# Attention kernel: the products for the softmax denominator go between the key tiles, and the exponentials take three banks each

## What was changed

Each group of three key tiles now carries one group of denominator products behind its values (D in ORDER). In groups 2 to 5 it is that of a direct tile (8, 11, 14, 17); in groups 0 and 1 that of the two running sums of the chunk before, for which the sums have two buffers. Only the last of the ten chunks of an image ends with its own sums' products. The reciprocal of a chunk moves behind the fourth addition of the next one. TensorE runs six score blocks ahead, in runs of six, and every exponential covers three banks. VectorE adds the 14 tiles that are not direct, the last of which is tile 16; the taps and the copy still follow the additions.

```diff
--- before.py
+++ after.py
@@ -448,13 +448,15 @@
         BANKS = 6
         RING = 6
         TILES = NT * HG
-        SIZES = (1, 2, 3)
-        AHEAD = 7
-        ORDER = "SSSSSPSSSSSSSPP"
-        DIRECT = 4
+        SIZES = (3,)
+        AHEAD = 6
+        ORDER = "SSSSSSPPSSSSSSPD"
+        GROUPS = NT // ORDER.count("P")
+        DIRECT = (8, 11, 14, 17)
         ACCS = 2
-        ADDED = NT - DIRECT
-        ADDS = ADDED - ACCS
+        ADDED = [kt for kt in range(NT) if kt not in DIRECT]
+        ADDS = len(ADDED) - ACCS
+        RECIPROCAL_AT = 4
         TAPS = 9
         PART = 384
         PARTS_OF_KEYS = N // PART
@@ -471,13 +473,14 @@
         op_end = op_first[1:] + [TILES]
 
         def adds_until_free(kt):
-            return kt + 1 if kt < ACCS else kt - ACCS + 1
+            at = ADDED.index(kt)
+            return at + 1 if at < ACCS else at - ACCS + 1
 
         k_sb = [k_first, sb("ak", [P, HG, N], F32R)]
         v_sb = [v_first, sb("av", [P, NT, P])]
         q_sb = [q_first, sb("aq", [P, HG, QW], F32R)]
         probs = sb("aprobs", [P, RING * HG, QW])
-        sums = sb("asums", [P, ACCS, HG, QW])
+        sums = sb("asums", [P, 2, ACCS, HG, QW])
         mx = sb("amx", [P, KEY_UNITS, HG * BLOCKS])
         top = sb("atop", [P, HG * BLOCKS])
         diag = sb("adiag", [P, HG, QW])
@@ -639,18 +642,26 @@
                                                        top[0:rows, h * BLOCKS + j:h * BLOCKS + j + 1], None, ALU.mult)
                 last.then_inc(diag_done, 1)
 
-            def add_probs(b, cb, kt):
+            def add_probs(b, cb, at):
                 w, n = where(cb)[3], b * CPB + cb
-                slot, acc = kt % RING * HG, kt % ACCS
+                kt, acc = ADDED[at], at % ACCS
+                total = sums[:, cb % 2, acc, :, 0:w]
+                slot = kt % RING * HG
                 dve.wait_ge(exp_done, 3 + n * OPS + op_of[kt * HG + HG - 1] + 1)
-                if kt < 2 * ACCS:
+                if at < 2 * ACCS:
+                    start = ADDED[at - ACCS] % RING * HG
+                    first = probs[:, start:start + HG, 0:w]
                     dve.wait_ge(den_mm, 1 + n)
-                    start = (kt - ACCS) % RING * HG
-                    first = probs[:, start:start + HG, 0:w]
                 else:
-                    dve.wait_ge(add_done, 1 + ADDS + n * ADDS + kt - 2 * ACCS + 1)
-                    first = sums[:, acc, :, 0:w]
-                nc.vector.tensor_tensor(sums[:, acc, :, 0:w], first, probs[:, slot:slot + HG, 0:w], ALU.add).then_inc(add_done, 1)
+                    first = total
+                    dve.wait_ge(add_done, 1 + ADDS + n * ADDS + at - 2 * ACCS + 1)
+                nc.vector.tensor_tensor(total, first, probs[:, slot:slot + HG, 0:w], ALU.add).then_inc(add_done, 1)
+
+            def invert(b, cb):
+                w, n = where(cb)[3], b * CPB + cb
+                dve.wait_ge(den_mm, 2 + n + 1)
+                dve.wait_ge(scaled, 1 + n)
+                nc.vector.reciprocal(rden[:, 0:w], ps_d[:, 0:w]).then_inc(den_done, 1)
 
             def convolve(b, cb, step):
                 g, c, i, w = where(cb)
@@ -675,8 +686,10 @@
                 n = b * CPB + cb
                 if shifted:
                     take_maxima(b, cb)
-                for kt in range(ACCS, ADDED):
-                    add_probs(b, cb, kt)
+                for at in range(ACCS, len(ADDED)):
+                    add_probs(b, cb, at)
+                    if cb and at == ACCS + RECIPROCAL_AT - 1:
+                        invert(b, cb - 1)
                 for step in range(6):
                     convolve(b, cb, step)
                 dve.wait_ge(pv_done, 7 + (n + 1) * NT)
@@ -684,9 +697,8 @@
                 nc.vector.tensor_copy(o_sb[:, i, 0:w], ps_o[:, 0:w]).then_inc(raw_done, 1)
                 for step in range(6, TAPS):
                     convolve(b, cb, step)
-                dve.wait_ge(den_mm, 1 + n + 1)
-                dve.wait_ge(scaled, 1 + n)
-                nc.vector.reciprocal(rden[:, 0:w], ps_d[:, 0:w]).then_inc(den_done, 1)
+                if cb == CPB - 1:
+                    invert(b, cb)
 
             def attend(shifted):
                 with dve.Fori(0, B) as b:
@@ -708,15 +720,12 @@
                 for o in ops:
                     t, end = op_first[o], op_end[o]
                     for kt in sorted({t // HG, (end - 1) // HG}):
-                        if kt >= RING:
-                            act.wait_ge(pv_done, 7 + n * NT + kt - RING + 1)
-                            act.wait_ge(add_done, 1 + ADDS + n * ADDS + adds_until_free(kt - RING))
+                        act.wait_ge(pv_done, 7 + n * NT + kt - RING + 1)
+                        old, before = (kt - RING, 0) if kt >= RING else (kt + NT - RING, 1)
+                        if old in DIRECT:
+                            act.wait_ge(direct_mm, 1 + len(DIRECT) + (n - before) * len(DIRECT) + DIRECT.index(old) + 1)
                         else:
-                            act.wait_ge(pv_done, 7 + n * NT + kt - RING + 1)
-                            if kt + NT - RING < ADDED:
-                                act.wait_ge(add_done, 1 + n * ADDS + adds_until_free(kt + NT - RING))
-                            else:
-                                act.wait_ge(direct_mm, 1 + n)
+                            act.wait_ge(add_done, 1 + ADDS + (n - before) * ADDS + adds_until_free(old))
                     act.wait_ge(score_mm, 1 + n * OPS + o + 1)
                     slot = t % (RING * HG)
                     nc.scalar.activation(probs[:, slot:slot + end - t, 0:w], ps_s[:, t % BANKS:t % BANKS + end - t, 0:w], ACT.Exp,
@@ -728,8 +737,10 @@
 
         @block.tensor
         def _(pe):
-            for counter in (max_mm, score_mm, direct_mm, den_mm):
+            for counter in (max_mm, score_mm):
                 pe.sem_inc(counter, 1)
+            pe.sem_inc(den_mm, 2)
+            pe.sem_inc(direct_mm, 1 + len(DIRECT))
             pe.sem_inc(pv_done, 7)
             pe.wait_ge(consts_set, 3)
 
@@ -779,20 +790,33 @@
                                             probs[:, kt % RING * HG + h, 0:w], start=(kt == 0), stop=(kt == NT - 1))
                 last.then_inc(pv_done, 1)
 
-            def denominators(b, cb):
+            def direct(b, cb, kt):
                 w, n = where(cb)[3], b * CPB + cb
-                pe.wait_ge(den_done, 1 + n)
-                for kt in range(ADDED, NT):
-                    for h in range(HG):
-                        last = nc.tensor.matmul(ps_d[h * HD:(h + 1) * HD, 0:w], ones[:], probs[:, kt % RING * HG + h, 0:w],
-                                                start=(kt == ADDED), stop=False)
+                if kt == DIRECT[0]:
+                    pe.wait_ge(den_done, 1 + n)
+                for h in range(HG):
+                    last = nc.tensor.matmul(ps_d[h * HD:(h + 1) * HD, 0:w], ones[:], probs[:, kt % RING * HG + h, 0:w],
+                                            start=(kt == DIRECT[0]), stop=False)
                 last.then_inc(direct_mm, 1)
-                pe.wait_ge(add_done, 1 + ADDS + (n + 1) * ADDS)
-                for a in range(ACCS):
-                    for h in range(HG):
-                        last = nc.tensor.matmul(ps_d[h * HD:(h + 1) * HD, 0:w], ones[:], sums[:, a, h, 0:w],
-                                                start=False, stop=(a == ACCS - 1))
-                last.then_inc(den_mm, 1)
+
+            def summed(b, cb, acc):
+                w, n = where(cb)[3], b * CPB + cb
+                pe.wait_ge(add_done, 1 + ADDS + n * ADDS + ADDS - ACCS + acc + 1)
+                for h in range(HG):
+                    last = nc.tensor.matmul(ps_d[h * HD:(h + 1) * HD, 0:w], ones[:], sums[:, cb % 2, acc, h, 0:w],
+                                            start=False, stop=(acc == ACCS - 1))
+                if acc == ACCS - 1:
+                    last.then_inc(den_mm, 1)
+
+            def denominators(b, cb, group):
+                kt = (group + 1) * (NT // GROUPS) - 1
+                if kt in DIRECT:
+                    direct(b, cb, kt)
+                elif cb:
+                    summed(b, cb - 1, group)
+                if group == GROUPS - 1 and cb == CPB - 1:
+                    for acc in range(ACCS):
+                        summed(b, cb, acc)
 
             def wait_inputs(b, cb):
                 g, c, i, w = where(cb)
@@ -802,11 +826,14 @@
 
             def chunk(b, cb, following):
                 t, kt = AHEAD, 0
-                for _ in range(NT // ORDER.count("P")):
+                for group in range(GROUPS):
                     for what in ORDER:
                         if what == "P":
                             values(b, cb, kt)
                             kt += 1
+                            continue
+                        if what == "D":
+                            denominators(b, cb, group)
                             continue
                         if t < TILES:
```

(3 more changed lines are left out.)

## The computation

```python
...
def _L0_conv_ref(x, w_qk, b_qk, w_v, b_v, w_pe, b_pe, w_proj, b_proj):
    qk = _conv1x1(x, w_qk, b_qk).reshape(B, h, 2 * d, N)      # B=4, h=8, d=32, N=48*48=2304
    v4 = _conv1x1(x, w_v, b_v)
    pe = _dwconv3x3(v4, w_pe, b_pe)
    v = v4.reshape(B, h, d, N)
    q, k = (qk[:, :, :d, :], qk[:, :, d:, :])
    attn = jnp.einsum('bhdi,bhdj->bhij', q, k) * SCALE
    attn = jax.nn.softmax(attn, axis=-1)
    out = jnp.einsum('bhdj,bhij->bhdi', v, attn)
    out = out.reshape(B, C, H, W)
    return _conv1x1(out + pe, w_proj, b_proj)

x = x + _L0_conv_ref(_gn(x), ...)               # the change acts in this attention
t = _to_tokens(x)
t = t + _L1_attn_ref(_ln_t(t), ...)             # attention within a window of 24 keys
t = t + _L1_ffn_ref(_ln_t(t), ...)              # eight experts, one for each token
x = _from_tokens(t, x)
```

## Where the time went without the edit

| what | value |
|---|---|
| median of three runs | 3351.98 us |
| profiled execution: its own time, and its span | 3348.45 us, 3346.6 us |
| busy share of the span: TensorE, VectorE, ScalarE | 86%, 70%, 50% |
| in this stage, 1168 to 1500 us (332 us): TensorE, VectorE, ScalarE busy | 331.98, 300.24, 261.09 us |
| granted TensorE clock in that stretch | 1.00 of full speed |
| VectorE, 480 queries: first filter tap, copy of the output, reciprocal (mean) | 0.53, 0.66, 3.16 us |

### Its profile

How to read it: one execution, slowest core, us unless ns; L and a number is a source line. 1 busy time by engine, 2 the same in 40 slices (tenths; PEclk the granted TensorE clock), 3 DMA queues, 4 the chain that set the end, 5 groups by cost and what they waited for, 6 DMA issues and landing times. The chain is left out here.

```text
span 3346.6 us, 55570 instructions
## 1 busy us (share of the span) xinstructions
PE 2877.7 (86%) x17883; PEld 1819.2 (54%) x17883; DVE 2330.7 (70%) x3141; ACT 1659.7 (50%) x2333; POOL 479.0 (14%) x315
## 2 busy tenths in 40 slices
PE   6876899999999999999999899788680599999973
PEld 5766444444444444444444376555580488888872
DVE  5663699888999899998989744433560466667753
ACT  3443688777788777777778522222220111221222
POOL 1222111111111011111111101000206100000016
PEclk9998899999999999999999999876655799999985
DMA  5668341422323142332311166543502322222216
GB/s 174 219 218 229 96 100 37 94 52 63 86 64 88 38 94 56 68 85 64 79 37 38 55 212 226 182 123 121 212 8 89 102 63 65 73 63 63 74 55 197
DMA packets 223000, 339.63 MB, mean 101 GB/s; under 512 B 22112, under 2 KB 203936, under 8 KB 217504
## 3 DMA queue, kind: packets, MB, share of 16 engines
q1 hardware_dynamic: 193184, 289.27, 31.1%
q10 hardware_dynamic: 22656, 28.32, 2.4%
q0 software_dynamic: 6912, 18.88, 1.7%
HBM read 199.18 MB, written 137.23 MB: 101 GB/s over the span
## 5 line engine op out<-in xcount | busy, mean ns | idle before, releaser
L722 ACT ACTIVATE aprobs<-ass 128x960 f32<-128x960 f32 (+5 forms) x1440 | 1223.2, 955 | 338.5 <-PE ass L764 338.5
L653 DVE TENSOR_TENSOR asums<-asums,aprobs 128x1920 f32<-128x1920 f32 (+1 forms) x400 | 831.5, 2150 | 0.0
L1869 ACT ACTIVATE erelu<-eph,eb 128x480 f32<-128x480 f32 x192 | 127.2, 662 | 607.3 <-PE eph L1954 572.1
L778 PE MATMUL aso<-aprobs,v_first 128*32 128x480 f32 (+1 forms) x2880 | 328.2, 558 | 0.0
L778 PE MATMUL aso<-aprobs,av 128*32 128x480 f32 (+1 forms) x2880 | 328.1, 558 | 0.0
L1967 PE MATMUL epy<-ew,ehid 128*120 128x256 f32 x2304 | 287.1, 286 | 12.2 <-DVE ey L1913 11.9
L598 POOL TENSOR_TENSOR ao<-ao,arden 128x480 f32<-128x480 f32 (+1 forms) x40 | 100.9, 2521 | 1342.3 <-DVE arden L689 1342.3
L1967 PEld LDWEIGHTS epy<-ew,ehid 128*120 128x120 f32 x2304 | 281.3, 188 | 14.3 <-DVE ey L1913 13.4
L1954 PE MATMUL eph<-ext,ew 128*128 128x480 f32 x1152 | 256.6, 381 | 10.0 <-DVE ew L1883 6.2
L764 PE MATMUL ass<-q_first,k_first 128*128 128x480 f32 (+1 forms) x864 | 227.9, 395 | 17.6 <-issue 13.4
L1954 PEld LDWEIGHTS eph<-ext,ew 128*128 128x128 f32 x1152 | 216.2, 189 | 43.7 <-issue 10.3
(11 more groups left out here) (194 smaller groups left out, 3592.3 us busy)
## 6 DMA issues: line engine op xcount, KB each, us to landing
ew_in<-w SPq DMA_DIRECT2D x16, 1024.0 KB, 8.3
slots<-gzeros SPq DMA_DIRECT2D x18, 640.0 KB, 8.0
ex<-slots SPq DMA_DIRECT2D x24, 480.0 KB, 6.1
results<-ey SPq DMA_DIRECT2D x24, 480.0 KB, 4.0
cx<-x SPq DMA_DIRECT2D x4, 2304.0 KB, 8.7
v_tok<-cvt SPq DMA_DIRECT2D x24, 384.0 KB, 2.5
qh<-chi SPq DMA_DIRECT2D x24, 384.0 KB, 2.5
kh<-chi SPq DMA_DIRECT2D x24, 384.0 KB, 3.1
```

The lines of the kernel that those rows point to most:

```text
L653: nc.vector.tensor_tensor(sums[:, acc, :, 0:w], first, probs[:, slot:slot + HG, 0:w], ALU.add).then_inc(add_done, 1)
L722: nc.scalar.activation(probs[:, slot:slot + end - t, 0:w], ps_s[:, t % BANKS:t % BANKS + end - t, 0:w], ACT.Exp, scale=SCALE).then_inc(exp ...
L778: last = nc.tensor.matmul(ps_o[h * HD:(h + 1) * HD, 0:w], v_sb[g][:, kt, h * HD:(h + 1) * HD], probs[:, kt % RING * HG + h, 0:w], start=(k ...
L1869: nc.scalar.activation(relu[:, f % 2], ps_h[f % 4][:, 0:RW], ACT.Relu, bias=b1_sb[:, e, f:f + 1]).then_inc(relu_done, 1)
```

## Expected

TensorE was taken to bound the stage, with no work removed: 36 turn stalls of 1.5 us less 40 chunk gains of 0.8 gave +22 us at most, taken as +16: 3368 us, range 3320 to 3400.

## On the chip

New time over old: 1.0111, so slower.

The changed kernel takes 3383.86 us (median of four runs, 3374.45 to 3397.86) against 3351.27 us before: 1.0111 times as long, 95% interval 1.0061 to 1.0162, 32.6 us more. The profiled execution took 3376.54 us, with a span of 3374.5 us.

The account below looks back on a forecast made before the run.

Parts of the forecast that it names:

- a wrong subtraction: Groups of a chunk: 0.18 us each won, some 1.1 a chunk, less perhaps 0.1 a group; counted as 0.8 gained a chunk.
- a discount without ground: Final sum: +22 us at most taken as +16, as an exponential that ends sooner shortens both.
- The wait, 1.5 us a turn: Chunk's turn: VectorE's copy ready 9.5 us after the last group's start, TensorE wants the bank at 8.0 and stalls 1.5.
- The gain, 0.8 us a chunk: Groups of a chunk: fewer score stalls on ScalarE's small exponentials, less a later second value tile; 0.8 us gained a chunk.
- Image turns, priced at nothing: Four image ends: the extra products hide the 1.5 us stall, so only 36 turns were charged.
- +22 "at most": Whole stage: 36 x 1.5 of stalls less 40 x 0.8 of gains, +22 us at most.
- +16: Whole kernel: slowdown taken from +22 at most, giving 3368 us.
- The other side, 3306 us: Chunk's turn: copy comes in time, only the gain remains, about 3306 us; chance of faster by over 0.5% 0.24.
- the 1.1 us a chunk: Scores of a chunk: runs of seven take 1.86 us, should take 1.68; 0.18 a group, some 1.1 us.
- the part that returns: Second value tile of a group: needs the 1.38 us exponential of the three scores just made, may cost 0.1 a group.

## Afterwards

### Why the prediction was right, and where it was not

The direction and the range held: 3368 us was forecast, 16 us slower, in a range of 3320 to 3400, and 3383.86 was measured, 32.6 us slower. The forecast had half of the slowdown: a wrong subtraction took 12 us from it and a discount without ground 6, and the image turns had no term.

**The main cause** is that the spread denominators uncover VectorE's copy of a chunk's output. Before, 4.8 us of denominator products stood between a chunk's last values and the next chunk's scores; after, the next chunk's first values wait for the copy, 49.2 us in all over 35 turns. With the six filter taps moved behind the copy, and nothing else altered, that wait is gone, the stage is 50.7 us shorter and the kernel takes 3345.15 us (0.9975 of before, 0.9953 to 0.9998); with three more taps ahead of the copy the wait grows by 82 us and the kernel took 3506.05 us in one run.

**The wait, 1.5 us a turn.** The prediction followed the chain from the scores that open a chunk's last group over an exponential of 1.38 us, VectorE's last addition and six taps to the copy, 9.5 us, against values wanted after 8.0. Right: the first values started 1198.19 - 1188.71 = 9.48 us behind those scores, and the wait was 1.35. Taps which nobody waits for delay a copy that TensorE waits for, because VectorE takes them in order: the copy started 3 us after the values that it reads had ended, right behind the taps. The Trainium skill says that VectorE's queue is strictly first in, first out ("TensorE: Matmul & The Clock Gate", "Architectural detail: the array is 16× 32×32, not 1× 128×128"). The trace agrees, with these 3 us.

**The gain, 0.8 us a chunk.** This term was mis-sized: 6 x (6.64 - 6.57) = 0.4 us a chunk of six groups. The slip is in the prediction's own subtraction. It took 0.18 us a group as won, since longer exponentials let the runs of scores go on without a wait, and 0.1 a group as lost at the second tile of values; that leaves 6 x 0.08 = 0.5, and it counted 0.8. Both parts came out near their price. Against the kernel with spread denominators and the old runs, the scores of a group take 3.00 us instead of 3.16, and the values 2.65 instead of 2.57.

What the prediction did not see is that this gain needs the spread denominators. The runs of six with three-bank exponentials, made alone, lengthened a group from 5.84 to 6.23 us in five of six and the kernel to 3418.49 us (1.0191 of before, 1.0148 to 1.0233): behind one tile of values six banks are not free soon enough. In the change a denominator tile fills that gap, so the two parts are only near neutral together.

**Image turns, priced at nothing.** The sum had no term for the turn from one image to the next, on the ground that the extra products at an image's end hide the copy there. They do, and TensorE does not wait for the copy at these turns, but from copy to copy the turns took 4.0, 4.1 and 1.6 us more. At the third, 0.8 of the 1.6 are the two groups without denominators in an image's first chunk, 6.24 us instead of 5.84; some 0.6 of the rest is only that an image's first copy now lies farther behind its values than the last copy of the image before does. At the first two, which are turns of TensorE's loop over the images, there is besides a stop of 2.80 and 2.51 us instead of 1.85 and 1.50, and 1.5 us each for the lower granted clock behind it. In one profile each: with either part of the change alone these stops were 1.5 to 1.7 us; with both parts and the copy ahead of all taps, 2.74 and 3.22. Why both parts together lengthen the stop was not tried.

**The sum.** The prediction's terms gave +22 "at most", and it took +16, on the ground that an exponential which ends sooner would shorten both the wait and the gap. The waits did come out at 49.2 us, under its 36 x 1.5 = 54, but the gain was smaller by more, and the result lay on the other side of +22. With its own 0.5 us a chunk the terms give 54 - 20 = +34, close to the measured 32.6; that closeness is partly luck, since the turns are not in it. By the traces the chunks within images lost 29.6 us from copy to copy in spite of the 49.2 us of waits, which leaves 19.6 won. Most of it is the 0.4 us a chunk, and about 4 us are from elsewhere: a stop of TensorE of 1.25 to 1.34 us for an exponential ahead of the last values of three images, which the kernel before had and the changed one has not. The stage's 39.3 us from first copy to last are these 29.6 and the 9.8 of the image turns, but for rounding. The medians differ by 32.6; the unchanged rest of the kernel moves by more than 10 us between profiles.

**The other side, 3306 us, if the copy came in time.** This figure took the 1.1 us a chunk won without the part that returns. With the copy in time the kernel took 3345.15 us: the gain behind the wait was never 46 us, but 18 of the stage within images, less 7 at the image turns.

### What to carry to other kernels

Before moving work that only seems to sit at the end of a stage, list what it hides: an end block of 4.8 us covered a chain of exponential, addition, filter and copy, and spreading it cost more than it won until the copy stood first. On an engine that works in order, put what another engine waits for ahead of what nobody waits for. Two parts of a change can be worth something only together, so time a part alone before calling it a gain.

### What the runs showed of the hardware

The granted clock fell behind some stops of TensorE and not behind others. With all taps ahead of the copy a stop of 3.59 us was followed by 0.61 for 2.9 us and 0.72 for 2 us more; in the changed kernel a stop of 2.80 us was followed by 0.56 and 0.75, that is mostly the lower of the two levels, 1.2 of 2.4 GHz. Its waits of 1.35 and 1.85 us for the copy left the clock at 1.00, but one wait of 1.93 us, in the last image, did not (timeline of TensorE, and two stretches behind the wait):

```profile
1715.33 2.22 PE L789 MATMUL aso<-aprobs,v_first 128*32 128x384 f32 x16 [1.93 <-DVE ao L697]
```

```profile
1715.30:1717.20 1.90, 1.87 (x16) 0.61 (x16) 1.83 (x3) 0.00 (x0) 0.00 (x0) 0.67 0.00 0
```

From 1717.2 to 1719.4 us it was 0.51. A wait of 1.95 us later in the same image left it at 1.00. And with the taps behind the copy a stop of 3.22 us at an image turn left it at full speed, in the view by windows of that run (the stop, then what follows):

```profile
1128.30:1131.40 3.10, 0.00 (x0) 0.00 (x0) 2.92 (x6) 0.00 (x0) 0.00 (x0) 1.00 0.00 0
1131.40:1134.50 3.10, 3.05 (x22) 1.36 (x22) 3.06 (x3) 2.10 (x2) 0.00 (x0) 1.00 0.02 8
```

So the length of a stop alone did not decide it. The Trainium skill ("TensorE: Matmul & The Clock Gate", "What's actually happening") says that the hardware judges TensorE's recent activity in windows that run on regardless of the kernel. These rows fit that, and no run here tested it. Where the clock fell, it cost about the same whatever the stop: 1.6 us behind the stop of 3.59, 1.5 behind 2.80 and 2.51, and 1.6 behind 1.93 (its two tiles of values and six scores of 384 queries took 4.25 us, against 2.67 behind a wait of 1.85 in the image before). A stop of 2 to 3.5 us can therefore cost some 1.5 us beyond its own length, or nothing.
